# Reordering the front of a token tower: groups in pairs, a shared norm chain, interleaved column chains

## The chip, the cores and the metric

The kernel runs on one core of a Trainium2 chip. The metric is the device time in microseconds (us) of one execution. Three executions of the kernel before took 191.12, 191.73 and 190.25 us.

## The reference, cut to what matters

2048 tokens (8 sequences of 256) pass through an embedding, a state-space layer and a mixture of experts with a model width of 128.

```python
emb = jnp.take(W.T, x, axis=0) + b + pe            # h, width 128
u   = layernorm(h)
Bu  = einsum('blh,ph->blp', u, B_bar)              # complex, 64 states
xs  = associative_scan over time of Lambda_bar * x + Bu
h   = h + gelu(2 * einsum('blp,hp->blh', xs, C_tilde).real + D * u)
xn  = layernorm(h)
logits = einsum('btd,ed->bte', xn, router_w) + router_b   # 8 experts
topk_val, topk_idx = top_k(logits, 2); weights = softmax(topk_val)
a = silu(h1) * h2          # h1, h2: two halves of fc1 of the chosen expert
h = h + sum over the 2 choices of weight * (fc2 a + bias)
```

## The kernel before, in words

**Groups.** The 2048 tokens stand in four groups (g = 0 to 3) of four 128-row tiles, two sequences to a group. The front takes each group through these steps, and the names are those of the functions:

- `embed` (VectorE, L477): waits for the gathered rows, adds the positions, takes statistics (L482), then `scalars` (L457). `scalars` is the norm chain: four aggregations, then some nine tiny dependent steps that end with `rstd` and `nmr`; one call serves one group.
- `normed_u`, `copy_uT` (ScalarE) and `turn_u`, `b_times_u` (TensorE): the normed rows, their transposes, and the product with the input matrix `bbar`.
- `scan` (VectorE, L526): rotate by cosine and sine, add, a scan over time (L534), rotate back into `zrot` (L537, L538). `zrot` has one buffer.
- `outputs` (TensorE, L909) in two halves, `gelu` (ScalarE, L785), `add_gelu` (VectorE, L541: add, statistics, then `scalars` again).
- `normed_x`, `copy_xnT`, `second_rows` (ScalarE), `turn_x`, `logits` (TensorE).
- `choose` (VectorE, L553: the two best experts), `positions` (TensorE, L954) and `find_slots` (VectorE, L574: the row of each token in a DRAM tensor sorted by expert). After them GpSimd writes the group's rows with eight indirect DMAs (`scatter_rows`, L347 and L354).

**Ahead of the first scan** VectorE makes per-state columns (128 partitions by one element): `exp_col` and angles (L402 to L435), then after `embed(0)` the inverse and the radius (`radius_and_inverse`, L437), the input matrix (L488 to L502), `embed(1)`, and `output_matrix` (L504: `cmat`, `diag`, one column of `decay`).

**Part tables.** The experts' 39 tiles of 128 rows are listed in three parts: tiles 0 to 8 once groups 0 and 1 are counted, 9 to 16 once group 2 is, 17 to 38 once group 3 is (`FULL`, `SPAN`). For parts 0 and 1 `early_counts`, `early_owners`, `early_table` (VectorE) alternate with `count_rows`, `find_ends`, `list_tiles` (TensorE). SyncE (L254 to L270) waits for the table of a part, reads three row numbers, waits for the scatters of the groups in it, and then loads the tiles one by one (L258).

**Tile loop.** For tile i: `turn(i + 2)`, `first(i + 1)` (a gate half L1054 and a linear half L1064), `second(i)` (L1078, L1080) on TensorE; `turn_copy`, `gate` (L850), `keep` (L862) on ScalarE; `expert_weights(i + 2)` (a copy of 516 columns, L668) and `gated(i)` (L679) on VectorE; `scatter_result(i)` on GpSimd (L365). Up to tile 7 the linear half and the second product have one PSUM bank each (`sides`, `MIXED = 8`), so that the linear half of tile i + 1 waits for `gated(i)`; from tile 8 they alternate.

**The order is written out by hand.** VectorE's front is at L695 to L725: `embed(0)`, columns, `embed(1)`, `scan(0)`, `embed(2)`, `add_gelu(0)`, `scan(1)`, `choose(0)`, `embed(3)`, `find_slots(0)`, `add_gelu(1)`, `scan(2)`, `choose(1)`, `find_slots(1)`, `early_counts(0)`, `add_gelu(2)`, `early_owners(0)`, `scan(3)`, `early_table(0)`, `choose(2)`, two `expert_weights`, `find_slots(2)`, `early_counts(1)`, `add_gelu(3)`. The rest of group 3 stands inside the tile loop: `turn_last_x` on TensorE ahead of `first(1)`, `normed_x(3)` and `copy_xnT(3)` on ScalarE in tile 0, `logits(3)` after `second(0)`, `choose(3)` after `gated(1)`, `positions(3)` after `second(1)`, `find_slots(3)` after `gated(2)`. GpSimd's order is

```python
for g in range(NG - 1):
    scatter_rows(g)
scatter_result(0)
scatter_result(1)
scatter_rows(NG - 1)
for i in range(2, NTILES):
    scatter_result(i)
```

Of the kernel before, what the change touches and what calls it, by code (L numbers as in the profile page):

```python
# [15 lines left out]
P = 128  # L16
D = 128
# [30 lines left out]
NPRM = 7 + NH + GT * NR  # L48
# [7 lines left out]
MIXED = 8  # L56
# [15 lines left out]
def lm_tower(nc, tok, emb_table, emb_b, pos, prm_in, b_mat, c_mat, router_w, router_b, w_all, b2, out):  # L72
    with ExitStack() as ctx:
# [58 lines left out]
        stats = sb("stats", [P, GT, 6])  # L132
        mv = sb("mv", [P, 2, 2, GT, 2])
        rstd = sb("rstd", [P, 2, 2, GT])
        root = sb("root", [P, 5, GT])
        root_h = sb("root_h", [P, GT, NR])
        root_p = sb("root_p", [P, GT, NR])
        nmr = sb("nmr", [P, 2, 2, GT])
# [5 lines left out]
        zrot = sb("zrot", [P, 2, GW])  # L144
        gel = sb("gel", [P, GW])
# [46 lines left out]
        ps_xT = banks[5:7]  # L192
        ps_lg = banks[7][:, 0:GT * NE]
        ps_pos = banks[7][:, GT * NE:2 * GT * NE]
# [3 lines left out]
        ps_t = banks[6]  # L198
        ps_g = banks[1:3]
        ps_l = [banks[3], banks[5]]  # L200
        ps_o = [banks[4], banks[7]]
# [9 lines left out]
        s_n1 = sem("s_n1"); s_un = sem("s_un"); s_uTp = sem("s_uTp"); s_uT = sem("s_uT")  # L211
        s_bu = sem("s_bu"); s_rotin = sem("s_rotin"); s_zrot = sem("s_zrot"); s_y = sem("s_y")
        s_gel = sem("s_gel"); s_n2 = sem("s_n2"); s_xn = sem("s_xn"); s_rows = sem("s_rows")
# [9 lines left out]
        s_ys = sem("s_ys")  # L223
# [154 lines left out]
        def _(dve):  # L378
# [3 lines left out]
            def begin(ins):  # L382
                ins.then_inc(s_dve, 1)
                n[0] += 1

            def settle():
                dve.wait_ge(s_dve, n[0])

# [10 lines left out]
            series = prm[:, 7 + NH:7 + NH + GT * NR]  # L399
# [37 lines left out]
            def radius_and_inverse():  # L437
                begin(v.tensor_tensor(C(DEN), LR, LR, ALU.mult))
                step(v.tensor_tensor(C(T1), LR, C(STEP), ALU.mult))
                step(v.scalar_tensor_tensor(C(DEN), LI, LI, C(DEN), ALU.mult, ALU.add))  # L440
                step(v.reciprocal(C(DEN), C(DEN)))
                begin(v.tensor_tensor(C(R1), LR, C(DEN), ALU.mult))
                step(v.tensor_tensor(C(I1), LI, C(DEN), ALU.mult))
                begin(v.tensor_tensor(C(P1), C(I1), BOT, ALU.mult))
                step(v.tensor_tensor(C(Q1), C(R1), BOT, ALU.mult))
                begin(v.scalar_tensor_tensor(C(P1), C(R1), TOP, C(P1), ALU.mult, ALU.subtract))
# [30 lines left out]
            def embed(g):  # L477
# [6 lines left out]
                if g >= 2:  # L484
                    dve.wait_ge(s_un, GT * (g - 1))
# [682 lines left out]
```

## Time and profile before

| what | value |
|---|---|
| median of three runs | 191.12 us |
| the profiled execution | 191.25 us |
| its span, first to last instruction | 189.5 us |
| mean granted TensorE clock | 0.818 of full speed |
| busy: TensorE, VectorE, ScalarE, GpSimd | 126.5, 123.4, 72.3, 92.8 us |

A profile is one execution. A timeline row has the start in us from the span's start, the duration, the engine, the source line, the operation, what it writes and reads, and in brackets the idle time of the engine before it with what ended it. PE is TensorE, DVE VectorE, ACT ScalarE, POOL GpSimd, SP SyncE. "remote" is a releaser that the trace doesn't name. The ends of TensorE's matmuls are modelled.

### The profile page before, as it was taken

The numbers are of one execution on the slowest core, as the hardware profiler recorded it, in microseconds if no ns is written. First come the engines' busy times: TensorE is split into PE (matmuls) and PEld (weight loads), VectorE is DVE, ScalarE is ACT, GpSimd is POOL, SyncE is SP. The second block draws the span as 40 slices with busy tenths as digits, with TensorE's granted clock in tenths as the row PEclk, the third lists the DMA queues.
The fourth block names the chain that finished last, engine by engine and source line by source line (L and its number), as shares of the span: only waits on it lengthen the run. The fifth ranks groups of instructions, "written<-read, shape, count | busy, mean of one in ns | idle before, by whom it ended". The sixth has DMA issues, their size and how long they took to land.

```text
span 189.5 us, 3561 instructions
## 1 busy us (share of the span) xinstructions
PE 126.5 (67%) x791; PEld 104.4 (55%) x791; DVE 123.4 (65%) x498; ACT 72.3 (38%) x230; POOL 92.8 (49%) x118
## 2 busy tenths in 40 slices
PE   0003744966948956949885079999999999997000
PEld 0001314736728636937773068888988988995000
DVE  0898869799998689682572133556667777662074
ACT  2014270470461150173431033656656655664000
POOL 5787760000178676276257724465555565566200
PEclk9999995795885885575879556999999999999555
DMA  4221266050060171241032113333300001100294
GB/s 114 73 55 43 55 136 157 0 168 3 10 215 28 51 217 43 58 114 60 28 98 74 56 44 98 96 90 101 98 23 22 31 20 43 42 29 27 85 397 183
DMA packets 13429, 15.57 MB, mean 82 GB/s; under 512 B 3019, under 2 KB 9429, under 8 KB 13410
## 3 DMA queue, kind: packets, MB, share of 16 engines
q1 hardware_dynamic: 9458, 8.17, 16.3%
q0 software_dynamic: 2784, 5.28, 8.8%
q10 hardware_dynamic: 1168, 1.90, 2.9%
q8 instruction: 7, 0.11, 0.2%
q14 instruction: 12, 0.10, 0.2%
HBM read 9.53 MB, written 6.27 MB: 83 GB/s over the span
## 4 chain that ended last, share of the span: by engine, by line
PE 28%; another core or an unknown queue 7%; issue 7%; ACT 4%; DVE 3%; DMA 3%; POOL 1%; POOLq 0%; ACTq 0%; DVEq 0%
PE bank L1078 7%; PE bank L1054 7%; PE bank L1064 7%; PE bank L1044 4%; PE bank L1080 2%; DMA yres<-results 2%; ACT ysb L862 2%; ACT sil L850 2%; DVE ysum L754 1%; DVE res L757 1%; DMA results<-ysb,dest 1%; POOL results L365 1%; ACT rows L796 1%; DVE act_h L679 0%
## 5 line engine op out<-in xcount | busy, mean ns | idle before, releaser
L354 POOL DMA_INDIRECT sorted_rows<-rows,slot x32 | 33.7, 1054 | 38.6 <-DVE slot L581 29.8
L679 DVE SCALAR_TENSOR_TENSOR act_h<-bank,w1b,sil 128x128 f32<-128x128 f32 x78 | 23.7, 346 | 23.6 <-PE bank L1064 11.0
L1064 PE MATMUL bank<-xT,w1b 128*128 128x128 f32 x156 | 26.6, 298 | 8.0 <-DVE act_h L679 7.2
L668 DVE COPY w1b<-w_sb 128x516 f32 x39 | 20.4, 522 | 14.8 <-issue 7.4
L365 POOL DMA_INDIRECT results<-ysb,dest x22 | 21.6, 983 | 16.6 <-ACT ysb L862 15.2
L1064 PEld LDWEIGHTS bank<-xT,w1b 128*128 128x128 f32 x156 | 22.9, 212 | 8.5 <-DVE act_h L679 7.6
L365 POOL DMA_INDIRECT results<-ysb,xt x17 | 16.8, 986 | 21.9 <-ACT ysb L862 21.6
L1078 PE MATMUL bank<-w_sb,act_h 128*128 x156 | 26.3, 294 | 1.5 <-ACT ysb L862 1.0
L850 ACT ACTIVATE sil<-bank,w1b 128x128 f32<-128x128 f32 x78 | 24.5, 365 | 7.2 <-remote 5.5
L1054 PE MATMUL bank<-xT,w1b 128*128 128x128 f32 x156 | 25.9, 292 | 0.0
L1054 PEld LDWEIGHTS bank<-xT,w1b 128*128 128x128 f32 x156 | 24.2, 219 | 0.2
L841 ACT COPY xT<-bank 128x128 f32<-128x128 f32 x39 | 10.4, 265 | 35.6 <-issue 17.4
L1078 PEld LDWEIGHTS bank<-w_sb,act_h 128*128 128x128 f32 x156 | 22.1, 205 | 2.5 <-issue 2.4
L287 POOL DMA_INDIRECT res<-emb_table,tok_sb x16 | 15.5, 966 | 5.3 <-issue 4.4
L917 PE MATMUL bank<-cmat,zrot 128*128 128x128 f32 x32 | 10.2, 416 | 9.6 <-DVE zrot L538 9.6
L862 ACT ACTIVATE ysb<-bank,gate_w 128x128 f32<-128x128 f32 x39 | 14.6, 373 | 1.4 <-PE bank L1080 1.4
L790 ACT ACTIVATE gel<-bank 128x256 f32<-128x256 f32 x8 | 3.1, 384 | 30.8 <-PE bank L919 30.8
L1044 PE MATMUL bank<-ident,xt 128*128 128x128 f32 x39 | 13.3, 342 | 1.8 <-ACT xT L841 1.8
L897 PE MATMUL bank<-ident,un 128*128 128x128 f32 x16 | 4.1, 355 | 15.3 <-ACT un L775 15.3
L917 PEld LDWEIGHTS bank<-cmat,zrot 128*128 128x128 f32 x32 | 7.7, 297 | 10.0 <-issue 10.0
L897 PEld LDWEIGHTS bank<-ident,un 128*128 128x128 f32 x16 | 2.5, 161 | 18.8 <-issue 17.7
L918 PE MATMUL bank<-cmat,zrot 128*128 128x128 f32 x32 | 9.1, 382 | 0.0
(217 smaller groups left out, 217.1 us busy)
## 6 DMA issues: line engine op xcount, KB each, us to landing
w_sb<-w_all SPq DMA_DIRECT2D x8, 386.0 KB
xt<-sorted_rows SPq DMA_DIRECT2D x39, 65.0 KB, 1.9
yres<-results SPq DMA_DIRECT2D x4, 256.0 KB, 4.5
yres<-results ACTq DMA_DIRECT2D x4, 256.0 KB, 4.9
sorted_rows<-pad SPq DMA_DIRECT2D x1, 520.0 KB, 5.9
sorted_rows<-rows,slot POOLq DMA_INDIRECT x32
out<-res SPq DMA_DIRECT2D x2, 256.0 KB, 2.7
out<-res ACTq DMA_DIRECT2D x2, 256.0 KB, 2.3
```

The costliest lines, as they stand in the source:

```text
L287: gp.indirect_dma_start(res[:, t, :], None, emb_table, bass.IndirectOffsetOnAxis(ap=tok_sb[:, t:t + 1], axis=0)).then_inc(s_gath[g], 16)
L354: gp.indirect_dma_start(sorted_rows[:, :], bass.IndirectOffsetOnAxis(ap=slot[:, k, t:t + 1], axis=0), rows[:, k, t, :], None).then_inc(s_s ...
L365: gp.indirect_dma_start(results[:, :], bass.IndirectOffsetOnAxis(ap=target, axis=0), ysb[i][:, :], None, bounds_check=bound, oob_is_err=Fa ...
L668: v.tensor_copy(w1b[i % 4][:, :], w_sb[:, bass.ds(at, W1)]).then_inc(s_wb, 1)
L679: v.scalar_tensor_tensor(act_h[i % 2][:, q], ps_l[sides(i)][:, q], w1b[i % 4][:, 2 * HID + 2 + c:2 * HID + 3 + c], sil[i % 2][:, q], ALU.a ...
L850: a.activation(sil[i % 2][:, q], ps_g[i % 2][:, q], ACT.Silu, bias=w1b[i % 4][:, 2 * HID + c:2 * HID + c + 1]).then_inc(s_sil, 1)
L862: a.activation(ysb[i][:, :], ps_o[sides(i)][:, 0:D], ACT.Identity, scale=gate_w[:, i:i + 1]).then_inc(s_oe, 1)
L917: te.matmul(q, zrot[:, 0, j * P:(j + 1) * P], cmat[:, 0, :], start=True, stop=False)
L1044: te.transpose(ps_t[:, 0:P], xt[:, i, 0:D], ident[:, :]).then_inc(s_tp, 1)
L1054: ins = te.matmul(ps_g[i % 2][:, c * P:(c + 1) * P], w1b[i % 4][:, c * P:(c + 1) * P], xT[i % 2][:, :], start=True, stop=True)
L1064: ins = te.matmul(ps_l[sides(i)][:, c * P:(c + 1) * P], w1b[i % 4][:, (2 + c) * P:(3 + c) * P], xT[i % 2][:, :], start=True, stop=True)
L1078: te.matmul(ps_o[sides(i)][:, 0:D], act_h[i % 2][:, c * P:(c + 1) * P], w_sb[:, bass.ds(at + W1 + c * D, D)], start=(c == 0), stop=False)
```

## The change

VectorE's order now takes groups in pairs. The norm chain (`norm`) can serve two groups in one call of double width, and the embedding of group 2 shares one with the second norm of group 1. `zrot` and `gel` get two buffers. The columns for the first scan are interleaved with `embed(0)`'s chain (`embed_and_radius`); `cmat`, `diag` and the column of `decay` move to ScalarE. All of group 3 comes ahead of the tile loop but `positions(3)`, which TensorE issues after `first(0)`. `turn_x` uses one bank for four transposes, so `copy_xnT` is one copy of 512 columns; `ps_lg`, `ps_pos` and `ps_l` get two banks by parity, and `MIXED` becomes 4. GpSimd's and SyncE's programs stay as they are.

```diff
-MIXED = 8
+MIXED = 4
-        zrot = sb("zrot", [P, 2, GW])
-        gel = sb("gel", [P, GW])
+        zrot = sb("zrot", [P, 2, 2, GW])
+        gel = sb("gel", [P, 2, GW])
-        ps_xT = banks[5:7]
+        ps_xT = banks[5]
+        ps_lg = [banks[7 - g % 2][:, 0:GT * NE] for g in range(NG)]
+        ps_pos = [banks[7 - g % 2][:, GT * NE:2 * GT * NE] for g in range(NG)]
-        ps_l = [banks[3], banks[5]]
-        ps_o = [banks[4], banks[7]]
+        ps_l = [banks[3], banks[7]]
+        ps_o = [banks[4], banks[6]]
...
-            def scalars(which, g, done):
+            def norm(*which):
+                at = NORMS.index(which[0]) * GT
+                n_c = GT * len(which)
+                q = slice(at, at + n_c)
+                for j in range(n_c):
+                    begin(v.bn_aggr(mv[:, at + j, :], stats[:, j, :]))
...
+            def embed_and_radius():
...
+                until(added)
+                stats_of(0)
+                until(x)
+                i = begin(v.scalar_tensor_tensor(C(DEN), LI, LI, C(DEN), ALU.mult, ALU.add))
+                x = begin(v.tensor_scalar(C(NN), C(T1), 1.4426950408889634, MAGIC, ALU.mult, ALU.add))
+                stats_of(1)
```

VectorE's order, ahead of the tile loop and in it:

```diff
-            embed(0)
-            radius_and_inverse()
-            input_matrix()
-            embed(1)
-            output_matrix()
-            scan(0)
-            embed(2)
-            add_gelu(0)
-            scan(1)
+            embed_and_radius()
+            embed_sums(1)
+            norm((0, 1))
+            scan_in(0)
+            scan_out(0)
+            scan_in(1)
+            scan_out(1)
+            gelu_sums(0)
+            norm((1, 0))
+            embed_sums(2)
+            gelu_sums(1, GT)
+            norm((0, 2), (1, 1))
             choose(0)
-            embed(3)
+            embed_sums(3)
             find_slots(0)
-            add_gelu(1)
-            scan(2)
+            norm((0, 3))
             choose(1)
+            scan_in(2)
             find_slots(1)
+            scan_out(2)
             early_counts(0)
-            add_gelu(2)
+            scan_in(3)
+            scan_out(3)
             early_owners(0)
-            scan(3)
+            gelu_sums(2)
+            norm((1, 2))
             early_table(0)
-            choose(2)
+            gelu_sums(3)
+            norm((1, 3))
             dve.wait_ge(s_table, 2)
             dve.wait_ge(s_w, 16 * NE)
             expert_weights(0)
+            choose(2)
             expert_weights(1)
             find_slots(2)
             early_counts(1)
-            add_gelu(3)
+            choose(3)
+            early_owners(1)
+            find_slots(3)
...
                 if i == 0:
-                    early_owners(1)
-                if i == 1:
                     early_table(1)
-                    choose(3)
                 if i == 2:
-                    find_slots(3)
                     late_counts()
```

ScalarE's order from the second group on:

```diff
             normed_u(1); copy_uT(1)
+            a.activation(warm[:, 0:1], ktab[0:1, 0:1], ACT.Gelu_apprx_tanh).then_inc(s_warm, 1)
             gelu(0)
-            normed_u(2); copy_uT(2)
+            gelu(1)
             normed_x(0); copy_xnT(0); second_rows(0)
-            gelu(1)
+            normed_x(1)
+            normed_u(2)
+            copy_xnT(1); copy_uT(2); second_rows(1)
             normed_u(3); copy_uT(3)
-            normed_x(1); copy_xnT(1); second_rows(1)
             gelu(2)
+            gelu(3)
             normed_x(2); copy_xnT(2); second_rows(2)
-            gelu(3)
...
+            normed_x(3); copy_xnT(3); second_rows(3)
```

TensorE's order (before, its first part ran `b_times_u(0)`, `turn_u(1)`, `outputs(0, 0)`, `outputs(0, 1)`, `b_times_u(1)`, `turn_u(2)`, `turn_x(0)`, `logits(0)`, `outputs(1, 0)`, `positions(0)`, `outputs(1, 1)`, `b_times_u(2)`, `turn_u(3)`, `turn_x(1)`, `logits(1)`, `outputs(2, 0)`, `positions(1)`):

```diff
+            b_times_u(0)
+            turn_u(1)
+            b_times_u(1)
+            outputs(0, 0)
+            outputs(0, 1)
+            outputs(1, 0)
+            outputs(1, 1)
+            turn_x(0)
+            logits(0)
+            turn_x(1)
+            positions(0)
+            turn_u(2)
+            logits(1)
+            b_times_u(2)
+            positions(1)
+            turn_u(3)
+            b_times_u(3)
             count_rows(0)
+            outputs(2, 0)
+            find_ends(0)
             outputs(2, 1)
-            b_times_u(3)
-            find_ends(0)
+            outputs(3, 0)
+            outputs(3, 1)
             turn_x(2)
+            list_tiles(0)
             logits(2)
-            list_tiles(0)
-            outputs(3, 0)
+            turn_x(3)
             positions(2)
+            logits(3)
             count_rows(1)
-            outputs(3, 1)
             find_ends(1)
...
             first(0)
+            positions(3)
             for i in range(NTILES):
                 if i + 2 < NTILES:
                     turn(i + 2)
-                if i == 0:
-                    turn_last_x()
                 if i + 1 < NTILES:
                     first(i + 1)
...
-                if i == 0:
-                    logits(3)
                 if i == 1:
-                    positions(3)
                     count_rows(2)
```

## Rows read from the trace of the kernel before

**Rows 1.** Busy time by stretch: us, then each engine (instructions), TensorE clock, DMA share.
```profile
82.00:112.00 30.00, 19.42 (x113) 15.71 (x114) 12.63 (x76) 9.29 (x33) 17.07 (x18) 0.69 0.25 68
...
104.00:108.00 4.00, 0.00 (x0) 0.00 (x0) 0.00 (x0) 0.00 (x0) 3.08 (x4) 0.50 0.26 78
```

**Rows 2.** Timeline of GpSimd: first row of two scatter bursts, a result, last row.
```profile
79.45 1.09 POOL L354 DMA_INDIRECT sorted_rows<-rows,slot  x1 [4.50 <-DVE slot L581]
...
96.08 1.00 POOL L365 DMA_INDIRECT results<-ysb,xt  x1 [2.70 <-ACT ysb L862]
97.38 0.97 POOL L354 DMA_INDIRECT sorted_rows<-rows,slot  x1 [0.30 <-issue]
...
106.23 0.96 POOL L354 DMA_INDIRECT sorted_rows<-rows,slot  x1 [0.31 <-issue]
```

**Rows 3.** SyncE's register moves of the tile loads, 76 to 83 and 98 to 110 us (ns min/median/max).
```profile
L258 SPq MOVE xt<-sorted_rows x7: 29/29/342, 76.5 to 81.9; - x7
...
L258 SPq MOVE xt<-sorted_rows x3: 13/697/708, 100.4 to 108.9; - x3
```

**Rows 4.** Waits from 96 to 112 us: us in total, times, longest.
```profile
DVE act_h L679 <- remote: 6.6, 1, 6.6
```

**Rows 5.** Timeline of TensorE in the tile loop: group 3's transposes, four second products.
```profile
85.33 1.60 PE L927 MATMUL bank<-ident,rows 128*128 128x128 f32 x4 [0.84 <-ACT rows L796]
...
88.76 1.22 PE L1078 MATMUL bank<-w_sb,act_h 128*128 x4
...
111.23 1.22 PE L1078 MATMUL bank<-w_sb,act_h 128*128 x4 [1.03 <-ACT ysb L862]
...
121.29 0.69 PE L1078 MATMUL bank<-w_sb,act_h 128*128 x4
...
172.26 0.61 PE L1078 MATMUL bank<-w_sb,act_h 128*128 x4
```

**Rows 6.** Timeline of VectorE: three column steps, the second free, the third dependent.
```profile
4.70 0.15 DVE L405 TENSOR_SCALAR col<-col 128x1 int32<-128x1 f32 x1
4.77 0.15 DVE L406 SCALAR_TENSOR_TENSOR col<-col,prm 128x1 f32<-128x1 f32 x1
4.95 0.16 DVE L407 SCALAR_TENSOR_TENSOR col<-col 128x1 f32<-128x1 f32 x1
```

**Rows 7.** Timeline of VectorE ahead of the second group: four marks.
```profile
10.68 0.69 DVE L480 TENSOR_TENSOR res<-res,pos_sb 128x512 f32<-128x512 f32 x1
...
19.39 0.34 DVE L501 SCALAR_TENSOR_TENSOR bbar<-bm,col,btmp 128x128 f32<-128x128 f32 x1
...
24.97 0.33 DVE L507 TENSOR_SCALAR cmat<-cm,col 128x128 f32<-128x128 f32 x1 [1.66 <-remote]
...
30.02 1.04 DVE L538 TENSOR_TENSOR zrot<-zst,sinw 128x512 f32<-128x512 f32 x1
```

**Rows 8.** Timeline of VectorE, 44 to 60 us: the first row of each block.
```profile
44.57 0.37 DVE L557 MAX8 top<-bank 128x8 f32<-128x8 f32 x4
...
46.34 0.68 DVE L480 TENSOR_TENSOR res<-res,pos_sb 128x512 f32<-128x512 f32 x1
...
47.96 0.38 DVE L460 BATCH_NORM_AGGREGATE mv<-stats 128x2 f32<-128x6 f32 x4
...
50.37 0.42 DVE L545 TENSOR_TENSOR res<-res,gel 128x256 f32<-128x256 f32 x1
...
52.21 0.38 DVE L460 BATCH_NORM_AGGREGATE mv<-stats 128x2 f32<-128x6 f32 x4
...
54.11 0.68 DVE L528 TENSOR_TENSOR rot<-bank,cosw 128x512 f32<-128x512 f32 x1
...
59.26 0.37 DVE L557 MAX8 top<-bank 128x8 f32<-128x8 f32 x4
```

**Rows 9.** Timeline of VectorE: group 2's slots, the gated product of tile 0.
```profile
78.43 0.22 DVE L581 TENSOR_REDUCE slot<-ptmp 128x8 int32<-128x64 f32 x1
...
84.56 0.59 DVE L679 SCALAR_TENSOR_TENSOR act_h<-bank,w1b,sil 128x128 f32<-128x128 f32 x2
```

More of the change, by code:

```diff
@@ L47 @@
 NH = len(EXP_TAYLOR) - 1
-NPRM = 7 + NH + GT * NR
+NORMS = [(0, 0), (0, 1), (1, 0), (0, 2), (1, 1), (0, 3), (1, 2), (1, 3)]
+NORM_DONE = {n: 2 * c for n, c in zip(NORMS, [1, 2, 3, 4, 4, 5, 6, 7])}
+NPRM = 8 + NH + 2 * GT * NR
 AHEAD = 3
@@ L455, in positions_bias @@
                                      embb_sb[:, None, :].to_broadcast([P, GT, D]), ALU.add))
-            def scalars(which, g, done):
-                st = mv[:, which, g % 2]
-                for j in range(GT):
-                    begin(v.bn_aggr(st[:, j, :], stats[:, j, :]))
+            def norm(*which):
[4 more added lines that the diff above has]
+                    begin(v.bn_aggr(mv[:, at + j, :], stats[:, j, :]))
@@ L461, in scalars @@
                 settle()
-                var, y, a, my, w = (root[:, i, :] for i in range(5))
-                begin(v.tensor_scalar(var, st[:, :, 1], EPS, None, ALU.add))
-                settle()
+                var, y, a, my, w = (root[:, i, 0:n_c] for i in range(5))
+                step(v.tensor_scalar(var, mv[:, q, 1], EPS, None, ALU.add))
                 step(v.tensor_scalar(y.bitcast(I32), var.bitcast(I32), -0.5, ROOT_GUESS, ALU.mult, ALU.add))
                 begin(v.tensor_tensor(a, y, y, ALU.mult))
-                begin(v.scalar_tensor_tensor(my, st[:, :, 0], -1.0, y, ALU.mult, ALU.mult))
+                begin(v.scalar_tensor_tensor(my, mv[:, q, 0], -1.0, y, ALU.mult, ALU.mult))
@@ L473, in scalars @@
+                step(v.tensor_tensor_scan(root_p[:, 0:n_c, :].rearrange("p j k -> p (j k)"),
+                                          root_h[:, 0:n_c, :].rearrange("p j k -> p (j k)"), series[:, 0:n_c * NR], 0.0,
                                           ALU.mult, ALU.add))
-                v.tensor_tensor(rstd[:, which, g % 2, :], root_p[:, :, NR - 1], y, ALU.mult).then_inc(done, 1)
-                v.tensor_tensor(nmr[:, which, g % 2, :], root_p[:, :, NR - 1], my, ALU.mult).then_inc(done, 1)
@@ L524, in _, with scan_in @@
             sin_b = both(sinw[:, 0:SEQ])
-            def scan(g):
+            def scan_in(g):
                 dve.wait_ge(s_bu, 2 * g + 1)
@@ L977, in _ @@
             te.transpose(ps_bT[:, P:2 * P], bbar[:, 1, :], ident[:, :]).then_inc(s_bbarTp, 1)
-            b_times_u(0)
-            turn_u(1)
-            outputs(0, 0)
-            outputs(0, 1)
-            b_times_u(1)
-            turn_u(2)
-            turn_x(0)
-            logits(0)
-            outputs(1, 0)
-            positions(0)
-            outputs(1, 1)
-            b_times_u(2)
-            turn_u(3)
-            turn_x(1)
-            logits(1)
-            outputs(2, 0)
-            positions(1)
             def count_rows(part):
@@ L999, in count_rows @@
                     pe.wait_ge(s_const, 1)
+                else:
+                    pe.wait_ge(s_table, 2 * part)
                 pe.wait_ge(s_seen, part + 2)
@@ L1127, in constant_columns @@
     top = np.repeat(np.array([1.0, 0.0], np.float32), P // 2)
-    fixed = [np.float32(PI / 2)] + [np.float32(c) for c in EXP_TAYLOR[1:] + ROOT_SERIES * GT]
-    return np.concatenate([top[:, None], 1 - top[:, None], np.tile(np.array(fixed, np.float32), (P, 1))], axis=1)
+    fixed = [np.float32(PI / 2)] + [np.float32(c) for c in EXP_TAYLOR[1:] + ROOT_SERIES * (2 * GT)]
+    return np.concatenate([top[:, None], 1 - top[:, None], np.tile(np.array(fixed, np.float32), (P, 1)),
+                           4 * top[:, None] - 2], axis=1)
 def kernel(**inputs):
```

258 lines of the change are left out of this document (141 added, 117 removed).

## The prediction

> **What bounds the kernel now.** I read the busy time by stretch first, then GpSimd's timeline, then TensorE's and VectorE's timelines around the stretch that stood out, and the waits last. Three stages show. Up to some 84 us VectorE is the engine that carries the front: its blocks follow one another almost without a gap [rows 8]. From tile 8 on TensorE sets a steady pace: its second products stand at 121.29 us for tile 8 and at 172.26 for tile 37 [rows 5], 50.97 us for 29 tiles, 1.757 us each. Between them lies a stage that nothing carries: from 82 to 112 us no engine is busy for more than 19.4 of 30 us, and from 104 to 108 only GpSimd works [rows 1].
>
> That stage is what the change can shorten, so I looked at what happens in it. GpSimd writes group 2's rows in a burst of eight DMAs from 79.45 us, then two tile results, and group 3's rows from 97.38 to 107.2 [rows 2]. While the second burst runs, SyncE's register moves for the tile loads take 697 ns in the median, where they took 29 ns from 76 to 83 us [rows 3]; VectorE stands 6.6 us before tile 4's gated product with a releaser that the trace can't name [rows 4]; TensorE's second product of tile 4 comes at 111.23 us [rows 5], four microseconds after the burst. The DMA engines are only 26% busy meanwhile [rows 1], so it is not their bandwidth. I call this the stall. Why a burst beside tile loads and matmuls slows SyncE and TensorE's signals, the trace doesn't say; I only use that it comes with group 3's burst and ends some three microseconds after it.
>
> **Part 1, the columns.** From the add at 10.68 us to the end of `bbar` at 19.73 [rows 7] VectorE runs the norm chain and the column chain one after the other. A dependent small step begins 0.18 us after the one before it, a free one 0.07 us after [rows 6]. The change lets two chains of together 33 small steps alternate, so that a step costs about 0.10 us, 3.3 us in all; the wide operations beside them (the add, four statistics and aggregations, four 128-wide products) I put at 2.8 us from their neighbours. `bbar` then ends at 10.68 + 6.1 = 16.8 us. With 0.07 per step it is 15.8; if nothing overlaps, 19.7. From there to the end of the first scan at 31.06 us [rows 7] before took 11.3 us; `cmat` and `diag`, with a wait of 1.66 us in front of them [rows 7], leave VectorE, and about half of that lay beside the first product on TensorE. So the first scan ends near 16.8 + 11.3 - 0.8 = 27.3 us, 3.7 us earlier, between 26 and 31. On ScalarE the three moved operations stand before `normed_u(0)`, while it waits for the first norm; there they cost nothing.
>
> The Trainium skill ("Perfetto Trace Analysis", Optimizing Scalar/DVE Operations) puts the fixed cost of a VectorE operation on SBUF at about 60 ns, and the latency shown in a profile at about twice that. By it, a step freed from waiting would save some 0.06 us, 33 of them 2 us, and the estimate for the first scan would come out a microsecond later. The trace disagrees: 0.18 us against 0.07 [rows 6].
>
> **Part 2, the front in pairs.** Prices of the blocks on VectorE are the distances in rows 8: `choose` 1.77 (44.57 to 46.34), the sums of an embedding 1.62, the sums of a GELU 1.84 (50.37 to 52.21), a norm chain 1.90 (52.21 to 54.11), a scan 5.15 (54.11 to 59.26), and `find_slots` 2.41 - 1.90 = 0.51. Before, the way from the first scan to group 2's slots takes 78.65 - 31.06 = 47.6 us [rows 7, 9]. The new order holds the same blocks on it, less one norm chain of 1.90 that is paid as four more aggregations (0.3), so less 1.6, and more one: the GELU sums and norm of group 3, 1.84 + 1.90 = 3.7, now stand ahead of `choose(2)`. That is 49.7.
>
> Waits change too. Pairs leave fewer of them in the first half, since every product has another group's block beside it. One is new: `early_table(0)` needs `list_tiles(0)`, which TensorE now issues behind `turn_x(2)`, and that needs ScalarE's four normed rows of the norm just finished. The same four transposes behind their rows took 1.60 us for group 3 [rows 5]; with two small products and the signals I put it at 2.4 us, and VectorE has `gelu_sums(3)` and all after it queued behind it. Against this some of the old gaps go. I take 1.3 us more waiting in all, between 1 us less and 4 us more. Group 2's slots come at 27.3 + 49.7 + 1.3 = 78.3 us, as good as before (78.65). The 3.7 us won at the first scan are spent on group 3's second norm.
>
> **Part 3, the start of the tiles.** After those slots VectorE has `early_counts(1)` (0.6, an estimate from the chain steps), `choose(3)` 1.77, `early_owners(1)` (1.1, the same), `find_slots(3)` 0.51 with half a microsecond of wait for `positions(3)`, which stands behind `first(0)`, and a weight copy (1.2): 5.7 us, so tile 0's gated product at 84.0, before 84.56 [rows 9]. Again no gain there, but from here on the tiles are free of group 3. TensorE's second product of tile 0 came at 88.76, 4.2 us after its gated product began, because the transposes of group 3 (from 85.33) and `first(1)` stood ahead of it [rows 5]. Now `first(1)` is issued while VectorE chooses, and the second product can follow at 84.8. A tile costs 1.76 us at 2.4 GHz and up to twice that at 1.2 GHz (the second products are 0.61 and 1.22 us long at 172.26 and 111.23 [rows 5]); at 3.2 us tile 1 is done at some 89 us and tile 2's second product stands at 91. The new banks of the linear halves let it run beside the gated product before.
>
> GpSimd starts group 2's burst at 79.1, 0.8 after the slots as before. A burst is eight DMAs of 1.265 us [rows 2], 10.1 us, to 89.2; then results 0 and 1, 1.3 us each, which are ready; then group 3's burst from 91.8, where it began at 97.38 [rows 2]. It is 5.6 us earlier. SyncE's loads of part 1 wait for group 2's rows and so meet this burst as they did before.
>
> **The sum.** The stall begins with two to three tiles done, as before, and ends with the burst, so the rest of the kernel moves by 5.6 us as a block: 189.5 - 5.6 = 183.9 us of span. The profiled execution took 1.75 us more than its span (191.25), and it stands 0.13 above the median, so **185.5 us**.
>
> **Rivals.** *The stall goes.* Its tile loads for part 0 run earlier (from 73 us), and the linear halves no longer wait for the gated product of the tile before; if one of these is its cause, tiles run through. From tile 2's second product at 91 us, 36 tiles at 1.757 us are 63.3, and some 3 us for tiles at the low clock: 157.3, where before tile 38 came 0.9 after 172.26 [rows 5]. 15.9 us are won, 175.3 us. Against it: loads and bursts still meet in the second burst [rows 2, 3].
>
> *The pairs don't shorten the front, and the shift is lost.* ScalarE now copies 512 columns at once and gates `logits` twice in a row; TensorE's products at 1.2 GHz cost twice. If these waits and the new one reach 4 us more than I count, group 2's slots come at 82, result 1 at 95, and group 3's burst begins at 96: 190 us. For it: half of the sum of part 2 is waiting that no row shows.
>
> *Slower: the stall covers both bursts.* If it hangs on a burst beside TensorE's matmuls, and no longer on the loads, tiles 0 and 1 crawl from 80 to 91 us too, as TensorE is in the tiles there now. Result 1 is then ready near 95, the second burst runs from 96 to 106, and TensorE leaves it at 109 with tile 2 or 3 instead of tile 4: 2 us earlier but one to two tiles of 3.2 us behind, so 1 to 4 us slower, 193.5 us. It decides if tile 1's result comes after 95 us. Against it: from 79.45 to 83 us the loads still ran at 29 ns a move beside the burst [rows 2, 3].
>
> **How the numbers follow.** My forecast, the block shift, gets 0.5, with its own range of 181.5 to 188.5 (one tile more or less in the stall, 3 us either way in the front). The stall gone gets 0.15, the lost shift 0.22, the slower case 0.13. What a measurement here can tell from no change is about 1% (the three runs span 0.8%), 189.2 to 193.0 us. Faster takes the first two and a fifth of the third: 0.69. Same takes most of the third and a part of the slower case: 0.18; slower has 0.13 with the tail of the third. The range for 8 in 10 goes from 175.5, which cuts half of the no-stall case, to 191.5, which cuts most of the slower one; its width comes from these cases, not from the row prices.
>
> **What would show it.** Right: `bbar` ends near 17 us and the first scan near 27; VectorE waits about 2 us before L618 (the part table) near 70 us; group 2's scatter burst starts at 79 and group 3's near 92; SyncE's moves are at 0.7 us in that second burst only; the products at 1.757 us per tile from some 115 us on. Wrong in part 2 if the first burst starts after 82. Wrong in the main step if GpSimd's second burst comes earlier and TensorE's restart after it does not follow by the same amount, or if there is no restart at all because TensorE never stood.

## The result and the profile after

The changed kernel takes 195.91 us in the median of ten executions, the kernel before 191.7 beside it: a ratio of 1.0213, 95% interval 1.0169 to 1.0256. It is slower, as the whole interval lies above 1 (whether by 2% or more stays open); the prediction was 185.5 us. Its profiled execution took 194.19 us, its span is 192.4, 2.9 more than before. Executions of one kernel differ (194.65 to 200.51 us here), so a ratio compares only those that ran undisturbed, and no total time is read from the profiles of `e1_list_early`, `e2_pauses`, `e3_rows_ahead`, `e10_gap1_every`, `e11_columns_gap2` and `e16_pairs_alone`, which are of longer ones.

VectorE's timeline shows where the plan held and where it broke. Line numbers are those of the changed kernel.

```profile
15.72 0.34 DVE L559 SCALAR_TENSOR_TENSOR bbar<-bm,col,btmp 128x128 f32<-128x128 f32 x1
...
26.26 1.08 DVE L592 TENSOR_TENSOR zrot<-zst,sinw 128x512 f32<-128x512 f32 x1
...
72.89 0.16 DVE L669 TENSOR_TENSOR tile_ri<-bank,row_t 1x9 int32<-1x9 f32 x1 [4.68 <-PE bank L1046]
...
81.25 0.22 DVE L632 TENSOR_REDUCE slot<-ptmp 128x8 int32<-128x64 f32 x1
...
92.46 0.23 DVE L627 TENSOR_TENSOR ptmp<-bank,pick 128x64 f32<-128x64 f32 x1 [6.34 <-remote]
...
94.03 0.60 DVE L730 SCALAR_TENSOR_TENSOR act_h<-bank,w1b,sil 128x128 f32<-128x128 f32 x2
```

`bbar` ends at 16.06 us and the first scan at 27.34, against 19.73 and 31.06 before [rows 7]. By the first row of the part table (72.89) some of that lead has gone into a wait of 4.68 us, and group 2's slots end at 81.47, 2.8 us later than before [rows 9]. Then comes the large loss: VectorE stands 6.34 us before group 3's slots with a releaser that the trace can't name, and tile 0's gated product comes at 94.03, before at 84.56 [rows 9].

TensorE's timeline, with the last product of `positions(3)`, the last work ahead of the gap, second products of tiles 0 and 4, and that of tile 37:

```profile
86.67 0.21 PE L1016 MATMUL bank<-pick,before 128*128 128x32 bf16 x2
...
88.34 0.19 PE L1046 MATMUL bank<-owner_a,weight_e 8*1 8x8 f32 x2
94.62 1.22 PE L1128 MATMUL bank<-w_sb,act_h 128*128 x4 [6.09 <-DVE act_h L730]
...
114.95 1.22 PE L1128 MATMUL bank<-w_sb,act_h 128*128 x4 [10.18 <-ACT ysb L926]
...
174.50 0.61 PE L1128 MATMUL bank<-w_sb,act_h 128*128 x4
```

The product that VectorE waits for ends at 86.88 in the records; VectorE goes on at 92.46, 5.6 us later. So it is not TensorE's work that is late but the news of it (or its real end, which is modelled here). The second such gap, before tile 4, ends 3.7 us later than before (114.95 against 111.23 [rows 5]); tile 37 is then 2.2 us behind (174.50 against 172.26).

GpSimd's timeline has a suspect beside both gaps: the first and last row of group 2's burst, two results, the first and last row of group 3's.

```profile
82.28 0.96 POOL L356 DMA_INDIRECT sorted_rows<-rows,slot  x1 [13.31 <-DVE slot L632]
...
91.12 0.96 POOL L356 DMA_INDIRECT sorted_rows<-rows,slot  x1 [0.30 <-issue]
97.30 0.99 POOL L367 DMA_INDIRECT results<-ysb,xt  x1 [5.22 <-ACT ysb L926]
99.90 0.99 POOL L367 DMA_INDIRECT results<-ysb,xt  x1 [1.60 <-ACT ysb L926]
101.20 0.96 POOL L356 DMA_INDIRECT sorted_rows<-rows,slot  x1 [0.30 <-issue]
...
110.04 0.96 POOL L356 DMA_INDIRECT sorted_rows<-rows,slot  x1 [0.30 <-issue]
```

VectorE's wait ends 0.4 us after the first burst's last scatter (92.08). ScalarE shows that the hold-up doesn't begin with the burst: 3.6 us into it (85.83) a product still reaches it at once, a transpose that ends at 87.18 in the records only at 93.79.

```profile
85.83 0.62 ACT L914 ACTIVATE sil<-bank,w1b 128x128 f32<-128x128 f32 x2 [0.61 <-PE bank L1104]
...
93.79 0.27 ACT L905 COPY xT<-bank 128x128 f32<-128x128 f32 x1 [7.24 <-remote]
```

As results 0 and 1 are now late, they hold group 3's burst back: it begins at 101.20, before at 97.38 [rows 2]. Busy time by stretch (us, then each engine, TensorE clock, DMA share) says the same as [rows 1] did, for two stretches now:

```profile
91.00:94.00 3.00, 0.00 (x0) 0.00 (x0) 0.76 (x3) 0.21 (x2) 0.96 (x1) 0.51 0.13 44
94.00:101.00 7.00, 6.38 (x39) 5.62 (x40) 3.93 (x23) 2.91 (x12) 1.99 (x2) 0.72 0.20 48
101.00:112.00 11.00, 3.31 (x29) 2.78 (x27) 2.97 (x14) 1.26 (x5) 8.36 (x9) 0.82 0.27 78
```

Between the bursts TensorE works 6.38 of 7 us. The DMA engines are 13% busy in the first of these stretches and 27% in the last, so their bandwidth is not what runs out. SyncE's loads, by stretch (82 to 91, then 101 to 112 us; ns min/median/max), exclude one suspect:

```profile
L260 SPq DMA_DIRECT2D xt<-sorted_rows x2: 333/334/336, 81.8 to 82.9; - x2
...
L260 SPq DMA_DIRECT2D xt<-sorted_rows x3: 13/715/717, 101.2 to 108.5; - x3
```

In the first burst SyncE loads nothing after 82.9 us, and TensorE's signals are late all the same. So loads are not needed for the hold-up; those that [rows 3] show slow are a fellow victim.

The front's own loss has the same face. ScalarE's GELUs of groups 2 and 3 lie in the bursts of groups 0 and 1, which the pairs have joined into 16 scatters without a break from 46.91 to 68.97 us:

```profile
63.52 0.38 ACT L854 ACTIVATE gel<-bank 128x256 f32<-128x256 f32 x1 [1.87 <-remote]
...
70.16 0.38 ACT L854 ACTIVATE gel<-bank 128x256 f32<-128x256 f32 x1 [2.85 <-remote]
```

### The profile page after: what moved, and what is told of

Read it like the earlier page. It is cut to its first block, busy times and chain, and to the rows that moved or that the text cites. A ratio compares the mean times of both kernels' runs of the same rounds, so it can differ in the third digit from the quotient of the medians.

```text
span 192.4 us, 3545 instructions
## 1 busy us (share of the span) xinstructions
PE 125.1 (65%) x791; PEld 101.5 (53%) x791; DVE 119.0 (62%) x483; ACT 73.1 (38%) x232; POOL 93.3 (48%) x118
## 4 chain that ended last, share of the span: by engine, by line
PE 33%; DVE 23%; issue 15%; another core or an unknown queue 12%; ACT 9%; DMA 4%; DVEq 1%; POOL 1%; ACTq 0%; POOLq 0%; SPq 0%
PE bank L1104 5%; PE bank L1128 5%; PE bank L1114 4%; ACT ysb L926 4%; PE bank L965 3%; ACT sil L914 3%; PE bank L966 3%; PE bank L1094 3%; DMA yres<-results 2%; PE bank L956 2%; PE bank L998 2%; PE bank L986 2%; DVE stats L601 2%; PE bank L1130 2%
## 5 line engine op out<-in xcount | busy, mean ns | idle before, releaser
L356 POOL DMA_INDIRECT sorted_rows<-rows,slot x32 | 32.8, 1025 | 40.7 <-ACT rows L874 18.2
L1128 PE MATMUL bank<-w_sb,act_h 128*128 x156 | 25.3, 286 | 16.4 <-ACT ysb L926 10.2
L1128 PEld LDWEIGHTS bank<-w_sb,act_h 128*128 128x128 f32 x156 | 21.5, 200 | 16.8 <-issue 16.8
L719 DVE COPY w1b<-w_sb 128x516 f32 x39 | 19.8, 508 | 13.8 <-issue 7.3
L1104 PE MATMUL bank<-xT,w1b 128*128 128x128 f32 x156 | 25.6, 290 | 0.0
L1114 PE MATMUL bank<-xT,w1b 128*128 128x128 f32 x156 | 25.1, 286 | 0.0
L1104 PEld LDWEIGHTS bank<-xT,w1b 128*128 128x128 f32 x156 | 24.3, 219 | 0.1
L1114 PEld LDWEIGHTS bank<-xT,w1b 128*128 128x128 f32 x156 | 21.9, 203 | 0.0
L956 PE MATMUL bank<-ident,un 128*128 128x128 f32 x16 | 4.9, 426 | 16.2 <-ACT un L839 16.2
L976 PE MATMUL bank<-cmat,zrot 128*128 128x128 f32 x32 | 8.1, 341 | 7.4 <-DVE zrot L592 3.9
L976 PEld LDWEIGHTS bank<-cmat,zrot 128*128 128x128 f32 x32 | 6.2, 242 | 8.6 <-issue 4.8
L986 PE MATMUL bank<-ident,rows 128*128 128x128 f32 x16 | 5.9, 434 | 6.5 <-ACT rows L861 6.4
```

Of the source, the lines that this page charges most:

```text
L356: gp.indirect_dma_start(sorted_rows[:, :], bass.IndirectOffsetOnAxis(ap=slot[:, k, t:t + 1], axis=0), rows[:, k, t, :], None).then_inc(s_s ...
L719: v.tensor_copy(w1b[i % 4][:, :], w_sb[:, bass.ds(at, W1)]).then_inc(s_wb, 1)
L976: te.matmul(q, zrot[:, g % 2, 0, j * P:(j + 1) * P], cmat[:, 0, :], start=True, stop=False)
L1104: ins = te.matmul(ps_g[i % 2][:, c * P:(c + 1) * P], w1b[i % 4][:, c * P:(c + 1) * P], xT[i % 2][:, :], start=True, stop=True)
L1114: ins = te.matmul(ps_l[i % 2][:, c * P:(c + 1) * P], w1b[i % 4][:, (2 + c) * P:(3 + c) * P], xT[i % 2][:, :], start=True, stop=True)
L1128: te.matmul(ps_o[sides(i)][:, 0:D], act_h[i % 2][:, c * P:(c + 1) * P], w_sb[:, bass.ds(at + W1 + c * D, D)], start=(c == 0), stop=False)
```

## The experiments

**Theory A**: while GpSimd's scatters follow one another with 0.3 us between them, what TensorE has done becomes known late; the change puts tiles 0 and 1 and the GELUs of groups 2 and 3 beside such bursts. **Theory B**: the front's new waits are the whole loss. **Theory C**: the loss is that results 0 and 1 stand ahead of group 3's burst. Ratios are to the kernel before, run beside each kernel, with 95% intervals.

**First set: the wait, the pauses, the order, the columns.**

```diff
 e1_list_early, on the changed kernel (TensorE)
-            turn_x(2)
             list_tiles(0)
+            turn_x(2)
             logits(2)
```

> The changed kernel with one swap on TensorE: the two small products that list group 0's and 1's tiles stand ahead of the four transposes of group 2, no longer behind them. Theory A (TensorE's signals are held up while GpSimd issues row scatters back to back, and tiles 0 and 1 now lie in group 2's burst): VectorE's wait for the part table falls from 4.68 us to under 1 us, the front and group 2's burst come 2 to 4 us earlier, the gated product of tile 0 still waits for the end of the burst, and the time falls by the same 2 to 4 us, to about that of the kernel before (ratio 0.99 to 1.01). Theory B (the new waits of the front are the whole loss): the same 2 to 4 us, but the first gated product comes within 3 us of group 2's slots. Theory C (the loss hangs on results 0 and 1 standing ahead of group 3's burst): no change, ratio 1.02.

1.008 (1.0022 to 1.0139), 1.3% under the changed kernel. The swap is worth that much, though the wait at the part table fell only to 2.84 us in its profile, where less than 1 was expected. Group 3's slots still wait 7.1 us for an unnamed releaser, to 1.1 us after the burst's last scatter, and the first gated product comes 13 us after group 2's slots, where B has 3: B falls as the whole cause.

```diff
 e2_pauses, on the changed kernel (GpSimd, groups 2 and 3)
                                               rows[:, k, t, :], None).then_inc(s_scat[g], 16)
+                        if g in (2, 3):
+                            gp.memset(idle[:, :], 0.0).then_inc(s_idle, 1)
+                            idled[0] += 1
+                            pool.wait_ge(s_idle, idled[0])
```

> The changed kernel with a pause on GpSimd behind each row scatter of groups 2 and 3: a memset of 1024 columns, some 0.8 to 1.2 us, so that a burst lasts 16 to 20 us where it lasted 10. Theory A (back-to-back scatters hold up TensorE's signals): the wait of 6.3 us before group 3's slots and the one of 10.8 us at tile 4 shrink to under 2 us, the gated product of tile 0 comes near 86 us where it came at 94, tiles run beside both bursts, and the time falls by 5 to 10 us against the changed kernel (ratio to before 0.96 to 1.0). Theories B and C: the bursts only last longer, results and loads come later, and the time stays or grows by up to 8 us (ratio 1.02 to 1.06).

1.0458 (1.0372 to 1.0544), the ratio that B and C forecast. Yet A's waits did go: no wait of a microsecond or more with an unnamed releaser stands in the list of waits from 85 to 125 us. What went wrong is the pause itself. The copies of tile weights on VectorE, from 96 to 125 us (ns min/median/max):

```profile
L726 DVE COPY w1b<-w_sb x12: 409/1660/1774, 96.4 to 124.3; 128x516 f32 x12
```

A copy that took 0.43 us alone takes 1.66 in the median beside memsets of 0.96 us. The Trainium skill ("SBUF — State Buffer", Who interferes with whom) says that VectorE and GpSimd contend for one port pair, an exclusive lock; the row agrees. The test of A needed a pause that leaves the port alone.

```diff
 e3_rows_ahead, on the changed kernel (GpSimd)
-            for g in range(NG - 1):
+            for g in range(NG):
                 scatter_rows(g)
-            scatter_result(0)
-            scatter_result(1)
-            scatter_rows(NG - 1)
-            for i in range(2, NTILES):
+            for i in range(NTILES):
                 scatter_result(i)
```

> The changed kernel with group 3's eight row scatters ahead of results 0 and 1 on GpSimd. Theory A: the second burst begins near 94 us, where it began at 101, and no tile runs until it has ended near 104; the four tiles that ran between the bursts now run behind them, so the 7 us are given back and the time is within 2 us of the changed kernel's (ratio to before 1.01 to 1.03). Theory C (results 0 and 1 ahead of the burst are the loss): restart after the burst 7 us earlier with the tiles between them already done, ratio 0.98 to 0.99.

1.0 (0.9955 to 1.0045): between A's range and C's, so it doesn't decide between them. The order is worth some 2%, as much as the whole loss; with e1's 1.3% and e13's 1.6% (below) that is more than the loss, so these shares overlap and can't be added. In its profile VectorE again waits 6.3 us before group 3's slots, which C has no place for.

For `e4_columns_alone` the kernel before took `embed_and_radius` and ScalarE's `cmat`, `diag` and `decay` column, and nothing else.

> The kernel before with part 1 of the change alone: the column chain interleaved with the first norm chain, and cmat, diag and the last decay column on ScalarE. If part 1 is worth what the profile of the changed kernel shows (the first scan ends at 27.3 us, where it ended at 31.06), and the rest of the front follows, the time falls by 2 to 4 us (ratio 0.98 to 0.99); if the front behind it waits for other things, the ratio is 1.0.

0.9873 (0.9801 to 0.9945). Group 2's slots end at 75.2 us, 3.4 earlier than before, so part 1 reaches them almost whole; 2.4 us are left at the end.

**Second set: short gaps.** Behind each row scatter stand four memsets of one element, each waited for; GpSimd is then idle or in memsets for 0.8 us between two scatters.

```diff
 e5_gaps_late (groups 2, 3), e6_gaps_all (all four), e7_gaps_list (all, with e1's swap): on the changed kernel; e8_columns_gaps (all): on e4
+                        for _ in range(4 if g in (2, 3) else 0):
+                            gp.memset(idle[:, :], 0.0).then_inc(s_idle, 1)
+                            idled[0] += 1
+                            pool.wait_ge(s_idle, idled[0])
```

> The changed kernel with a short gap on GpSimd behind each row scatter of groups 2 and 3: four memsets of one element, each waited for, some 0.5 to 0.8 us together, where the pause with memsets of 1024 columns held VectorE's copies back at 1.77 us instead of 0.43. Theory A (TensorE's signals don't come through while scatters follow one another with 0.3 us between them): the waits of 6.3 and 10.8 us go, no wait of VectorE or ScalarE with an unknown releaser over 2 us between 80 and 115 us, tile 0's gated product near 87 us, and the time falls by 4 to 9 us against the changed kernel (ratio to before 0.97 to 1.0). If only long pauses help, or none: ratio 1.02 or more.

Four executions from 193.13 to 201.84 us, too far apart for a ratio, and none below the 191.3 of the kernel before beside them: no gain is shown. But the profile answers the question. From 80 to 115 us VectorE and ScalarE have no wait of a microsecond or more with an unnamed releaser left. TensorE's second products run at 1.76 us through the burst of group 3, whose last scatter starts at 113.88, and stand only after it:

```profile
112.30 0.61 PE L1135 MATMUL bank<-w_sb,act_h 128*128 x4
...
114.06 0.61 PE L1135 MATMUL bank<-w_sb,act_h 128*128 x4
...
120.24 0.71 PE L1135 MATMUL bank<-w_sb,act_h 128*128 x4 [0.74 <-issue]
...
132.53 1.21 PE L1135 MATMUL bank<-w_sb,act_h 128*128 x4 [7.52 <-DVE act_h L737]
```

GpSimd's timeline has the reason: the gapped rows, then the results that piled up behind them, without gaps, from 116.01 to 131.29 us.

```profile
113.88 0.96 POOL L359 DMA_INDIRECT sorted_rows<-rows,slot  x1 [0.28 <-POOL idle L363]
114.84 0.53 POOL L363 MEMSET idle<- 1x1 f32 x4
116.01 0.99 POOL L374 DMA_INDIRECT results<-ysb,xt  x1 [0.64 <-POOL idle L363]
117.31 1.07 POOL L374 DMA_INDIRECT results<-ysb,xt  x1 [0.30 <-issue]
...
130.31 0.98 POOL L374 DMA_INDIRECT results<-ysb,xt  x1 [0.30 <-issue]
```

So it is neither group 3 nor the row scatters: a long run of scatters at 1.27 to 1.29 us, here of a dozen results, holds TensorE up, and rows with 0.8 us between them do not.

> The changed kernel with the same short gap behind all 32 row scatters. Theory A: the signals of group 2's and 3's output products come through in the bursts of groups 0 and 1 too, so that ScalarE's waits before their GELUs, 1.87 and 2.85 us in the changed kernel and up to 8.6 in others' profiles, go; group 2's slots come at 77 to 80 us instead of 81.25, and the time falls by 2 to 4 us more than with gaps in groups 2 and 3 alone (ratio 0.94 to 0.98). If the bursts of groups 0 and 1 do no harm: the same ratio as with gaps in groups 2 and 3 alone.

1.0022 (0.9957 to 1.0087): the forecast ratio was missed, as the piled results take the gain again. The front's part came: the two GELU waits are 1.27 and 0.96 us, and group 2's slots end at 79.7 us.

> Gaps behind all 32 row scatters and the tile list's two products ahead of group 2's transposes. If the new wait of the front (4.68 us before the part table) costs time of its own, another 2 to 4 us less than with the gaps alone; if it was only late signals, the same ratio within 1%.

0.9909 (0.9837 to 0.9982), 1.1% under e6. The swap is worth about the same with the gaps (1.1%) as without (1.3%), each known to about 1%.

> The kernel before with the interleaved columns and with the gap behind all 32 row scatters: no pairs. Theory A: group 3's burst no longer holds TensorE up from 98 to 111 us, and the time falls by 6 to 12 us against the 189.4 us of the columns alone (ratio 0.92 to 0.96). If the stall of the kernel before has another cause, ratio 0.98 to 1.0.

1.0113 (0.9956 to 1.0269), where 0.92 to 0.96 was expected: 2.4% above the columns alone. Tiles no longer stand in group 3's burst, but the results pile up here too (114.2 to 125.5 us), and in that time TensorE's second products, at 1.76 us until 116.55, wait until 123.50 and 129.64.

**Third set: gaps behind results as well.** `e9_gap2_every` (two memsets behind every scatter, with e1's swap), `e10_gap1_every` (one), `e12_gap3_every` (three), and `e11_columns_gap2` (two, on e4).

> The changed kernel with the tile list ahead of group 2's transposes and a gap of two one-element memsets behind every scatter, rows and tile results alike: a period of some 1.5 us instead of 1.27, a gap of 0.5 instead of 0.3. With four memsets behind the row scatters alone, tiles ran at 1.76 us each through both bursts and then stood 8 to 13 us while the results that had piled up followed one another with 0.3 us between them. Theory A: no such stand either now; 55 scatters from 79 us at 1.5 us end near 162, TensorE leaves the last tile near 160, and the time is 175 to 182 us (ratio 0.92 to 0.95). If a gap of 0.5 us is too short: stands as in the kernel before, ratio 0.97 to 1.0.

> The same with one memset, a gap of some 0.4 us. If the hold-up shrinks with the gap, ratio 0.95 to 0.99, above the one with two memsets; if any gap that waits for GpSimd's own memset is enough, the same 0.92 to 0.95; if it isn't the gap, 0.99 as with the row scatters alone.

> The kernel before with the interleaved columns and a gap of two memsets behind every scatter: no pairs. Theory A: the stands of 98 to 111 us and of the piled-up results shrink, 178 to 186 us (ratio 0.93 to 0.97), and the difference to the paired kernel with the same gaps is what the pairs are worth once signals come through: if they shorten the front as the prediction's second part had it, 2 to 5 us in their favour; if they don't, none.

> The changed kernel with the tile list early and a gap of three memsets, some 0.67 us, behind every scatter. Theory A: TensorE runs through at 1.76 us a tile, but 55 scatters at 1.63 us end near 168 us, so the results end later than with two: 178 to 186 us (ratio 0.93 to 0.97).

All four ratios missed: 1.0088 (1.0044 to 1.0131), 1.0059 (1.0004 to 1.0115), 1.0082 (1.0008 to 1.0156) and 1.0506 (1.0409 to 1.0602). e9 and e11 don't differ: with two memsets behind every scatter the pairs are worth nothing, as GpSimd sets the end (in e9 the last result starts at 175.76 us, 13 us after TensorE's last product). The slowest of the four is the clearest evidence for A. In e12 the stretch that [rows 1] show empty is full:

```profile
82.00:112.00 30.00, 29.46 (x232) 25.93 (x230) 18.92 (x75) 16.35 (x65) 21.38 (x68) 0.93 0.24 67
104.00:108.00 4.00, 4.00 (x34) 3.62 (x34) 2.46 (x7) 2.62 (x11) 2.93 (x10) 1.00 0.16 53
```

TensorE works 29.46 of 30 us where it worked 19.42, and the second product of tile 37 starts at 152.64 us, before at 172.26 [rows 5]; one more tile follows:

```profile
152.64 0.61 PE L1139 MATMUL bank<-w_sb,act_h 128*128 x4
...
153.50 0.71 PE L1139 MATMUL bank<-w_sb,act_h 128*128 x4
```

But GpSimd, which has 55 scatters to issue from there, falls behind. Behind results a gap of three memsets makes the period 2.0 us, where it is 1.62 behind rows, and the last result starts 28.6 us after TensorE's last product has ended:

```profile
180.99 0.98 POOL L377 DMA_INDIRECT results<-ysb,dest  x1 [0.65 <-POOL idle L354]
181.95 0.38 POOL L354 MEMSET idle<- 1x1 f32 x3
182.98 0.98 POOL L377 DMA_INDIRECT results<-ysb,dest  x1 [0.65 <-POOL idle L354]
```

The dose shows too. With one memset (e10, period 1.32 us in the bursts) the second product of tile 4 still follows that of tile 3 by 11.1 us; with two (1.5 us) the longest distance between two of them is 4.4, with three 3.0.

```profile
101.33 0.69 PE L1139 MATMUL bank<-w_sb,act_h 128*128 x4
...
112.45 1.22 PE L1139 MATMUL bank<-w_sb,act_h 128*128 x4 [8.62 <-issue]
```

**Fourth set: which part costs what.**

```diff
 e14_gaps_lag, e15_columns_lag: gaps of three memsets behind rows (e14 with e1's swap on the changed kernel, e15 on e4), and
-                pool.wait_ge(s_oe, i + 1)
+                pool.wait_ge(s_oe, min(i + 1 + (9 if i >= 2 else 0), NTILES))
 e16_pairs_alone, on the changed kernel
-            embed_and_radius()
+            embed_sums(0)
+            norm((0, 0))
+            radius_and_inverse()
+            input_matrix()
```

`e13_gaps_early` has gaps of three memsets in groups 0 and 1 alone.

> The changed kernel with a gap of three memsets behind the row scatters of groups 0 and 1 alone. If the joined bursts of these groups cost the front its 3 us (late signals before the GELUs of groups 2 and 3, then the wait of 4.68 us before the part table), group 2's slots come near 78 us and the time falls by 2 to 4 us (ratio 1.0 to 1.01); if not, it stays at 1.02.

1.005 (0.9965 to 1.0135), 1.6% under the changed kernel: the joined bursts account for about that much of the 2.1%, give or take 1%. VectorE's wait at the part table is

```profile
70.50 0.16 DVE L676 TENSOR_TENSOR tile_ri<-bank,row_t 1x9 int32<-1x9 f32 x1 [2.49 <-PE bank L1053]
```

2.49 us instead of 4.68, and group 2's slots end at 79.1. Group 3's slots still wait 5.63 us for an unnamed releaser.

> The changed kernel with the tile list early, gaps of three memsets behind the row scatters, and no gaps behind the tile results: from result 2 on each waits until nine more tiles are done, so that GpSimd follows the tiles at their own 1.76 us. Theory A: TensorE runs through both bursts and leaves its last product near 155 us; ten results follow at 1.29 us, the last near 168, and the time is 180 to 185 us (ratio 0.94 to 0.97). If results at 1.76 us hold TensorE up as well: 0.98 or more.

> The kernel before with the interleaved columns, the same gaps and the same late results, and no pairs. If the pairs shorten the front once signals come through, this is 2 to 5 us slower than the paired kernel with gaps; if they don't, the two are within 2 us.

0.9934 (0.9889 to 0.9978) with the pairs, 1.0063 (0.9989 to 1.0137) without: once TensorE is free the pairs, with the swap, win 1.3%, or 2.5 us, as expected of the difference. The paired kernel itself is far from the 0.94 to 0.97 expected. TensorE ends near 159 us in e14, but GpSimd stood idle from 107.2 to 112.6, waiting for tile 11, and its last result starts at 172.06.

> The changed kernel with the column chain back behind the norm chain, one after the other, so that the pairs stand without the interleaved columns. The columns alone gave 0.987, all parts 1.021: if the two add up, the pairs alone cost 3 to 4% (ratio 1.03 to 1.04); if the interleaved chains themselves lose in the pairs, where they lie beside the gathers of groups 2 and 3, 1.01 to 1.02.

Four executions from 191.57 to 199.82 us, against 190.17 for the kernel before, too far apart for a ratio. Whether the parts add up (1.03 to 1.04) or not (1.01 to 1.02) stays open.

**Last set: a shorter delay.** Nine becomes five.

> The changed kernel with the tile list early, gaps of three memsets behind the row scatters, and results that wait for five more tiles instead of nine. If the delay of nine tiles was what kept the time up, the last result leaves four scatters of 1.29 us earlier, near 167 us, and the ratio falls from 0.993 to 0.96 to 0.98. If the four results that GpSimd sends sooner hold TensorE up again by as much, 0.99 to 1.0.

> The same without the pairs: the kernel before with the interleaved columns, gaps of three memsets behind the row scatters and results five tiles late. 1 to 3 us above the paired one, as with nine tiles (1.006 against 0.993), if the pairs are worth that once signals come through; below it if they aren't.

0.9688 (0.9634 to 0.9742), a median of 185.01 us, with the pairs; 0.9801 (0.9736 to 0.9867) without. Both ratios came as forecast, and the pairs are again worth 1.1%; the last result moved by 3.1 us, where four scatters of 1.29 us were expected. GpSimd's timeline of e17 shows the period of the rows, 1.62 us, and the last result, 8.7 us earlier than in the changed kernel (177.72):

```profile
77.08 0.96 POOL L359 DMA_INDIRECT sorted_rows<-rows,slot  x1 [2.67 <-DVE slot L639]
78.04 0.38 POOL L363 MEMSET idle<- 1x1 f32 x3
78.70 0.96 POOL L359 DMA_INDIRECT sorted_rows<-rows,slot  x1 [0.28 <-POOL idle L363]
...
169.00 0.98 POOL L374 DMA_INDIRECT results<-ysb,dest  x1 [0.30 <-issue]
```

This version beats both kernels, the one before by 3.1% and the changed one by some 5% (0.9688 to 1.0213).

## Why the prediction missed, point by point

**Part 1 was right in its mechanism, and its exact hit is luck.** `bbar` ended at 16.06 us (16.8 predicted), the first scan at 27.34 (27.3). From the one to the other it took 11.28 us, as before (11.33): the 0.8 us credited for `cmat` and `diag` did not come, as VectorE now waits 1.26 and 0.94 us for the two halves of the first product there:

```profile
20.95 0.69 DVE L576 TENSOR_TENSOR rot<-bank,cosw 128x512 f32<-128x512 f32 x1 [1.26 <-PE bank L965]
...
22.59 0.69 DVE L578 TENSOR_TENSOR rot<-bank,sinw 128x512 f32<-128x512 f32 x1 [0.94 <-PE bank L966]
```

An early `bbar` made up for it. The rule of the Trainium skill ("Perfetto Trace Analysis", Optimizing Scalar/DVE Operations) gave an estimate of 28.3 for the first scan, a microsecond later, and so of 17.8 for `bbar`; the measured 16.06 sides with the rows' 0.18 and 0.07 us [rows 6]. Alone the part is worth 1.3% (e4).

**Part 2 was right in its blocks and missed a wait.** Group 2's slots came at 81.5 us, not 78.3. The failing term is the "1.3 us more waiting", within it the new wait of 2.4 us, which measured 4.68: late GELUs of groups 2 and 3 stand behind it. With gaps in the bursts of groups 0 and 1 the wait measures 2.49 and the slots come at 79.1 (e13). So the size was right to 0.8 us for a front whose signals come through; that joined bursts would delay them was not in the sum.

**Part 3 failed.** The step is that the stall "comes with group 3's burst", and so leaves tiles 0 and 1 alone: tile 0's gated product at 84.0 (measured 94.03) and group 3's burst at 91.8 (measured 101.20). Of these 9.4 us part 2 brought 3.2; the other 6.2 are tiles 0 and 1 standing. The stall comes with long dense runs of scatters beside TensorE's work, group 2's rows and results included (e5, e12). The new order put `find_slots(3)`, which needs TensorE's `positions(3)`, ahead of tile 0's gated product and both into group 2's burst; tiles 0 and 1 stood there until 94, and their results, late by that, pushed the second burst back. The shift as a block held, the other way round: against the kernel before the burst began 3.8 us later, TensorE came back 3.7 later, and the span grew by 2.9.

**The slower rival was the right mechanism at too low a chance**: it had 193.5 us, result 1 near 95 and TensorE free at 109; measured were 195.9, 99.9 and 114.95. What spoke against it was read too short: SyncE's moves at 29 ns from 76 to 83 us [rows 3] cover only the first three scatters of group 2's burst. The same source line of the kernel before, read on from 84 to 90 us, has

```profile
L258 SPq DMA_DIRECT2D xt<-sorted_rows x2: 15/358/702, 83.8 to 88.1; - x2
...
L258 SPq MOVE xt<-sorted_rows x1: 691/691/691, 87.3 to 87.3; - x1
```

as slow as in the second burst. ScalarE's timeline of the kernel before has the hold-up of TensorE's signals there as well, in a wait to 1.6 us after the last scatter of that burst (89.48) for a product whose record ended at 87.80:

```profile
91.05 0.63 ACT L850 ACTIVATE sil<-bank,w1b 128x128 f32<-128x128 f32 x2 [2.32 <-remote]
```

So the first burst had the hold-up too, and the trace showed it. That SyncE would be slow "in that second burst only" came true in the changed kernel because it loads nothing in the first one after 82.9 us. The lost shift, the second rival, is the part 2 miss (slots at 81.5, near the 82 of its condition). The rival in which the stall goes was right that something could remove it, but neither early loads nor the new banks did; gaps on GpSimd do.

**The 1.757 us per tile** returned from some 120 us on, 5 us later than predicted.

What isn't settled is why: no row shows what TensorE's completions wait for, nor whether the products themselves end late. A gap thins out the issue of the scatters and their writes alike, so the runs don't tell which of the two does it; nor do they show how many scatters a run needs (in e17, where results go in twos and threes at 1.29 us, no distance between second products exceeds 4.4 us). Theory A rests on the dose of gaps.

## What to carry to other kernels

Ask of every work moved beside another engine what that engine does to its signals, not only to its data: where a consumer waits microseconds, with an unnamed releaser, for a product whose record has ended, and an unrelated run of GpSimd scatters ends near that time, suspect the run and test it with gaps. Here gaps of three memsets and delayed results took the paired kernel with the swap from 1.008 to 0.9688, more than the pairs themselves are worth, but only where GpSimd had the time to spare; results that may be late should follow the tiles at the tiles' pace and not in a pile. And a row that speaks against a rival must cover the stretch in which the rival acts.

## What the runs showed of the hardware

Long runs of indirect scatters (eight rows and more) at a period of 1.27 to 1.29 us (0.30 us idle between two) left TensorE idle for 10.18 us (the changed kernel, before tile 4); at 1.32 us it still stood 8.62 us (e10); with three waited memsets of one element behind every scatter it ran 29.46 of 30 us (e12). A GpSimd memset of 1024 columns (0.96 us) stretches VectorE's copy of 516 columns from 0.43 to 1.66 us in the median (e2); with memsets of a single element the median stays at 0.43 (e12). Three of those made a scatter's period 1.62 us between the rows of group 2 and 2.0 us between results (e12), the latter still at 181 us, when TensorE had long ended; why the two differ no run shows.
